# Expert numbers of a double tile loaded one job ahead, and the weight split moved in front of the row scaling

**Trace summary.** One profiled execution on the slowest core, in us unless ns is written; L12 is line 12 of the kernel. 1 busy time (PEld: TensorE's weight loads), 2 busy tenths in 40 slices (PEclk: granted clock), 3 DMA queues, 4 the chain that ended last, 5 costly groups with the idle time before them and its releaser, 6 DMA issues.

```text
span 324.9 us, 10613 instructions
## 1 busy us (share of the span) xinstructions
PE 294.6 (91%) x3513; PEld 245.6 (76%) x3513; DVE 239.3 (74%) x581; ACT 192.6 (59%) x560; POOL 194.0 (60%) x222
## 2 busy tenths in 40 slices
PE   8698989999989778999998999979999799989960
PEld 7457778899879677888787877968779687887830
DVE  4658998888988987887786686857767678856440
ACT  2442467767555726866675857757667658755520
POOL 3376798997775127257564576546775546762443
PEclk9999999999999979999999999999999999999995
DMA  7799999999999963326454254633464234545233
GB/s 247 244 323 417 405 418 414 401 415 407 344 391 373 383 220 95 68 51 82 71 82 70 49 82 73 91 61 67 67 94 77 49 68 70 95 73 59 26 40 34
DMA packets 48441, 57.64 MB, mean 177 GB/s; under 512 B 22232, under 2 KB 42560, under 8 KB 46208
## 3 DMA queue, kind: packets, MB, share of 16 engines
q0 software_dynamic: 8896, 25.84, 30.6%
q1 hardware_dynamic: 34144, 27.69, 28.3%
q10 hardware_dynamic: 5344, 3.37, 3.3%
HBM read 42.93 MB, written 9.76 MB: 162 GB/s over the span
## 4 chain that ended last, share of the span: by engine, by line
PE 26%; issue 24%; POOL 18%; DVE 14%; ACT 9%; ACTq 4%; DVEq 2%; DMA 2%; POOLq 1%
PE ps L1306 9%; ACT w_parts L934 4%; POOL sel L565 4%; PE ps L1321 4%; DVE sel L1804 3%; POOL w_parts L565 3%; POOL w_parts L597 2%; POOL sel L597 2%; ACT sel L987 2%; PE ps L1097 2%; DVE xn L1845 2%; DVE xn L1848 2%; PE ps L1010 2%; PE ps L1322 2%; DVE sel L1806 2%
## 5 line engine op out<-in xcount | busy, mean ns | idle before, releaser
L1306 PE MATMUL ps<-sel,w_parts 128*128 128x128 f16 (+1 forms) x1824 | 131.5, 214 | 1.4 <-issue 0.8
L1306 PEld LDWEIGHTS ps<-sel,w_parts 128*128 x1824 | 110.9, 98 | 28.9 <-issue 3.1
L677 POOL DMA_INDIRECT out<-sel x34 | 54.2, 1595 | 69.9 <-DMA out<-sel 26.4
L987 ACT ACTIVATE sel<-ps,b1T 128x128 f32<-128x128 f32 (+1 forms) x304 | 79.2, 375 | 6.5 <-PE ps L1306 4.9
L1321 PE MATMUL ps<-w_parts,sel 128*128 x210 | 78.3, 379 | 0.2 <-DVE sel L1806 0.2
L1791 DVE SCALAR_TENSOR_TENSOR w_parts<-w_parts (+1 forms) x32 | 39.2, 1227 | 31.9 <-ACT w_parts L934 25.1
L1322 PE MATMUL ps<-w_parts,sel 128*128 x210 | 57.2, 272 | 0.0
L669 POOL DMA_INDIRECT sel<-tokens_split,sel x34 | 38.9, 1143 | 20.6 <-DVE sel L1749 10.9
L1806 DVE SCALAR_TENSOR_TENSOR sel<-sel 128x512 f16<-128x512 f32 x68 | 47.1, 692 | 2.3
L968 ACT ACTIVATE sel<-xn,sel 128x256 f32<-128x256 f32 x30 | 15.3, 508 | 40.6 <-DVE xn L1848 37.4
L934 ACT ACTIVATE w_parts<-w_parts (+1 forms) x32 | 33.5, 1049 | 9.0 <-issue 5.7
(11 more groups left out here) (257 smaller groups left out, 491.3 us busy)
## 6 DMA issues: line engine op xcount, KB each, us to landing
w_parts<-in_L_ffn_w SPq DMA_DIRECT2D x16, 1024.0 KB
out<-xs SPq DMA_DIRECT2D x16, 128.0 KB
tokens_split<-xsplit ACTq DMA_DIRECT2D x13, 128.0 KB
xs<-in_x ACTq DMA_DIRECT2D x2, 512.0 KB, 6.8
xs<-in_x SPq DMA_DIRECT2D x2, 512.0 KB, 7.5
near_rows<-w_parts SPq DMA_DIRECT2D x4, 256.0 KB, 9.3
xs<-in_L_ffn_b SPq DMA_DIRECT2D x1, 1024.0 KB
sel<-tokens_split,sel POOLq DMA_INDIRECT x34
```

What stands on the lines that cost most here:

```text
L677: pool.indirect_dma_start(out_rows, bass.IndirectOffsetOnAxis(column, 0), y_sb[q % 4][rows, :], None, compute_op=ALU.add).then_inc(s["scat ...
L987: silu = act.activation(h32[n][:, cols], ps_h[n][:, cols], ACT.Silu, bias=own[:, c:c + 1], scale=1.0 / (X_SCALE * W_SCALE))
L1306: mm = pe.matmul(ps_h[n][:, to], w, xT[n][:, a, side * wide:side * wide + wide], start=(i == 0), stop=(i == len(products) - 1))
```

**Starting point.**

| | before |
|---|---|
| median of three runs | 329.94 us (327.1 to 330.24) |
| the profiled execution | 326.77 us, span 324.9 us |
| PE busy | 294.6 us (91%) |
| DVE busy | 239.3 us (74%) |
| ACT busy | 192.6 us (59%) |
| POOL busy | 194.0 us (60%) |
| PE busy from 150 to 200 us | 48.69 us |
| PE busy from 200 to 250 us | 48.31 us |
| PE busy from 250 to 300 us | 47.55 us |

**Task.**

```python
def _L0_ffn_ref(x, gate_w, w1, b1, w2, b2):        # x (4, 512, 256), w1 (8, 256, 1024), w2 (8, 1024, 256)
    gate_probs = jax.nn.softmax(jnp.einsum('bsh,eh->bse', x, gate_w), axis=-1)
    top_v, top_i = jax.lax.top_k(gate_probs, 2)
    onehot = jax.nn.one_hot(top_i, E, dtype=x.dtype)
    comb_w = jnp.einsum('bsk,bske->bse', top_v, onehot)
    out = jnp.zeros_like(x)
    for e in range(E):
        h = jax.nn.silu(jnp.einsum('bsh,hf->bsf', x, w1[e]) + b1[e])
        y = jnp.einsum('bsf,fh->bsh', h, w2[e]) + b2[e]
        out = out + y * comb_w[..., e:e + 1]
    return out
```

**Modification.** Where two registers were loaded one by one, one register load now fills both: for the experts of a double tile (GpSimd, ScalarE, VectorE) and for the places of a weight unit (ScalarE, VectorE, at every fourth unit). VectorE loads the double tile's two numbers at the end of that tile's own job, and no longer in front of the bias addition one job later. ScalarE makes the high part of the weight unit before it scales the rows of the job before last, not after.

```diff
--- before.py
+++ after.py
@@ -377,10 +377,15 @@
             n = JOBS[q][1]
             return eng.value_load(tile_e[0:1, n:n + 1], min_val=0, max_val=E - 1)
 
-        def expert_in_pair(eng, q, i):
-
-            rank = 2 * JOBS[q][1] + i
-            return eng.value_load(order_i[0:1, rank + 1:rank + 2], min_val=1, max_val=E) - 1
+        def pair_registers(eng, name):
+
+            return [eng.alloc_register(f"{name}_{i}") for i in range(2)]
+
+        def experts_in_pair(eng, registers, q):
+
+            rank = 2 * JOBS[q][1]
+            eng.reg_load(registers, order_i[0:1, rank + 1:rank + 3])
+            return [eng.snap(r, min_val=1, max_val=E) - 1 for r in registers]
 
         def turned(eng, q):
 
@@ -408,9 +413,11 @@
 
             rank, j = u // 4, u % 4
             if j == 0:
-                places[:] = [eng.value_load(order_i[0:1, r:r + 1], min_val=1, max_val=E) if r else 0
-                             for r in (rank, rank + 1)]
-            before_, own = places
+                registers = pair_registers(eng, f"unit_{rank}") if rank == 0 else places[2]
+                eng.reg_load(registers, order_i[0:1, rank:rank + 2])
+                places[:] = [eng.snap(registers[0], min_val=1, max_val=E) if rank else 0,
+                             eng.snap(registers[1], min_val=1, max_val=E), registers]
+            before_, own, _ = places
             return own * 4 + (j - 2), before_ * 4 + j if j < 2 else own * 4 + (j - 4)
 
         def flag(eng):
@@ -681,13 +688,14 @@
                 tokens_gathered(q)
             pool.wait_ge(s["rt"], RT_LIST)
             tiles = tile_count(pool)
+            pair_of = pair_registers(pool, "pool_pair")
 
             def moe(q, k, live):
                 if live(1):
                     with filled(pool, tiles, q + 1):
                         column = list_column(q + 1)
                         if is_pair(q + 1):
-                            e = [expert_in_pair(pool, q + 1, i) for i in range(2)]
+                            e = experts_in_pair(pool, pair_of, q + 1)
                             turned(pool, q + 1)
                             for i in range(2):
                                 product = pool.tensor_tensor(slot_w[:, at(weight_column(q + 1, i))],
@@ -974,7 +982,7 @@
                     n = k % 2
                     with filled(act, tiles, q):
                         if is_pair(q):
-                            experts, wide = [expert_in_pair(act, q, i) for i in range(2)], HALF
+                            experts, wide = experts_in_pair(act, pair_of, q), HALF
                         else:
                             experts, wide = [expert_at(act, q)], P
                         biases = [b1T[:, bass.ds(e * FC, FC)] for e in experts]
@@ -987,10 +995,10 @@
                                 silu = act.activation(h32[n][:, cols], ps_h[n][:, cols], ACT.Silu, bias=own[:, c:c + 1],
                                                       scale=1.0 / (X_SCALE * W_SCALE))
                             silu.then_inc(s["silu_ok"], 1)
+                if 0 <= q < UNITS - 4:
+                    split_weights(q + 4)
                 if live(-2) and q < ALWAYS:
                     rows_scaled(q - 2)
-                if 0 <= q < UNITS - 4:
-                    split_weights(q + 4)
                 if q == 0:
                     act.wait_ge(s["from_ps"], 1)
                     act.activation(e_from[:, :], ps_from[0:E, 0:1], ACT.Copy).then_inc(s["from_ok"], 1)
@@ -999,6 +1007,7 @@
 
             act.wait_ge(s["rt"], RT_LIST)
             tiles = tile_count(act)
+            pair_of = pair_registers(act, "act_pair")
             expert_steps(moe, 2, 2)
 
 
@@ -1795,6 +1804,12 @@
                 split_weights(u)
             tiles = tile_count(dve)
             expert_of = [dve.alloc_register(f"own_expert_{n}") for n in range(4)]
+            pair_of, pair_bias = pair_registers(dve, "dve_pair"), []
+
+            def own_biases(q):
+
+                pair_bias[:] = [b2T[:, bass.ds(e * KC, KC)].rearrange("p (j o) -> p j o", o=1).to_broadcast([P, KC, HALF])
+                                for e in experts_in_pair(dve, pair_of, q)]
 
             def halves(q, n, h):
 
@@ -1829,6 +1844,8 @@
                         halves(q + 1, m, 0)
                 if q + 1 < ALWAYS and live(-1):
                     (pair_out if is_pair(q - 1) else rows_out)(q, k, m)
+                if live(0) and is_pair(q):
+                    own_biases(q)
 
             def rows_out(q, k, m):
 
@@ -1850,13 +1867,11 @@
             def pair_out(q, k, m):
 
                 sides = ps_y[m].rearrange("p (j a r) -> p a j r", j=KC, a=2)
-                own = [b2T[:, bass.ds(expert_in_pair(dve, q - 1, i) * KC, KC)].rearrange("p (j o) -> p j o", o=1)
-                       .to_broadcast([P, KC, HALF]) for i in range(2)]
                 dve.wait_ge(s["y_ps"], q)
                 wait(dve, "y_ok", q - 2)
                 for i in range(2):
                     rows = rows_of_half(i)
-                    low = v.scalar_tensor_tensor(out=y_turn[m][:, :, rows], in0=own[i], scalar=H_SCALE * W_SCALE,
+                    low = v.scalar_tensor_tensor(out=y_turn[m][:, :, rows], in0=pair_bias[i], scalar=H_SCALE * W_SCALE,
                                                  in1=sides[:, 1, :, rows], op0=ALU.mult, op1=ALU.add)
                 low.then_inc(s["y_low_ok"], 1)
                 wait(dve, "y_low_ok", q)
```

**Estimate beforehand.** From 135 us on TensorE was taken to bound the kernel, so only its three waits before transposes (4.6 us) could move the end. Terms 3.2 + 0.7 = 3.9 us took 329.9 to 326.0 us, range 323.6 to 328.6 in 8 of 10.

**After the run.** Change in run time: -1.5%.

The kernel with the change took 323.13 us (median of four runs, 322.14 to 324.47), the kernel before beside it 329.56 us (327.10 to 330.24): ratio 0.985, with an interval of 0.9805 to 0.9895. The profiled execution took 323.13 us with a span of 321.3 us, where that of before had 326.77 and 324.9. The median lies 0.5 us under the low end of the range forecast (323.6); the ratio that was forecast, 326.0/329.94 = 0.988, lies in the interval.

What follows compares the result with a forecast made beforehand.

Steps and rivals of the forecast that it cites:

- The step that failed: Sum of gains on TensorE's waits before double tiles' transposes: 3.2 + 0.7 = 3.9 us, of 4.6 us waited.
- The second term: ScalarE's split ahead of row scaling, plus one register load for two: 0.7 us for both.
- the first: VectorE's register loads moved one job earlier, from in front of the bias addition: about 3.2 of TensorE's 4.6 us go.
- The rival: ScalarE's split outlasts its idle time where unit registers load; scaling 0.7 us late, 4.9 us lost, 331.6 us; no chance given.

**Why the prediction was right in direction and in the waits, and too small.**

**The main cause.** TensorE runs nearly without a pause through the experts' jobs, and had 4.6 us of waits left: three double tiles (jobs of 64 rows of each of two experts) whose sum VectorE delivered too late for the transposes that follow it. The change removes all of them. In the stretch from the first expert product to the last double tile's transposes TensorE has the same 2384 matmuls and nearly the same busy time (164.55 and 164.28 us), and the stretch shrank from 170.53 to 165.85 us, by 4.68. Delaying the sums again, with extra work on VectorE, brought 7.4 us of such waits back, and the kernel took 333.23 us in place of 323.13. This part of the forecast, that only these waits count and that they go to the end, held.

**The step that failed** is the way the gain was added up: 3.2 us for taking VectorE's register loads out from in front of its bias addition, and 0.7 us for the new order on ScalarE (weight split ahead of row scaling) and the joint register loads together, 3.9 us in all, where 4.6 us of waits went. Two things were wrong in it.

- The second term was mis-sized, and the first was too small. With the order on ScalarE alone, and VectorE's two loads left in front of its bias addition, all 4.6 us went (323.97 us). With only the loads for a weight unit's places made joint 3.1 us went (325.83 us). With VectorE's numbers loaded one job ahead alone 4.2 us went (324.96 us) where 3.2 had been counted, and with all register loads as in the change but the old order all 4.6 (323.44 us).
- The terms don't add. VectorE was late by 1.3 to 1.7 us at each of three double tiles, and each edit alone wins most of that or more, except the weight units' loads at the second tile (0.4 us). What the second edit wins beyond the first only makes VectorE earlier than it need be: with the whole change the first sum ends 1.30 us before TensorE asks for it.

**Why VectorE was late at all** had not been asked. VectorE and ScalarE ran in a closed round before: VectorE's sum, ScalarE's scaling, ScalarE's split, VectorE's split, the next halves, the next sum. ScalarE waited 28.2 us for VectorE's sums and VectorE 23.4 us for ScalarE's splits between 135 and 295 us. A round took 4.91 us, but 6.0 to 6.6 us in every fourth job, where registers were loaded for a unit; TensorE's job takes 5.28. Four such rounds come to about 21.2 us (3 x 4.91 + 6.48, an estimate) against 21.1 of TensorE, so there was next to nothing to win back lateness with. The split ahead of the scaling breaks the round (those waits are 1.1 and 1.8 us after). The joint register loads cut the long round to 5.5 to 5.9 us, so that with the old order four rounds come to about 20.3 us.

How far the round carries is shown only in part. With the units' loads alone made joint, TensorE's waits at the three double tiles fell from 1.31, 1.69 and 1.63 us to none that the profile lists, 1.29 and 0.25. At the first tile these loads stand in the same step of VectorE as the sum, so they act on it at once. At the third they lie two steps earlier, and that lateness was still there at the sum. At the second they lie three steps earlier and mattered little; there the two loads in front of the bias addition (1.13 us of idle time) count. So that lateness was carried on by the round rests on one double tile of one trace, and on the sums above; beyond that it is argued.

**The rival**, a scaling held up by the split in front of it, with 331.6 us, did not happen: ScalarE's own wait is now for TensorE (33.7 us before its Silu between 135 and 295 us), so it has time for both.

**What stays open.** The kernel before was measured on three occasions, with medians of 329.56 us (4 runs), 327.54 (7) and 328.20 (13); against these the change's 323.13 us is 6.4, 4.4 and 5.1 us less, and only the first of them was taken beside it. The forecast was 3.9 us. The profiled spans differ by 3.6 us, of which the stretch gives 4.68 less and the routing ahead of it and the tail together 1.08 more. The 24 runs of the kernel before spread over 3.6 us (326.65 to 330.24), and nothing here tells what makes them differ. So the stretch explains 4.7 us; that the first comparison shows more, and that the median fell just under the range forecast, isn't explained. The differences between the partial edits are of the size of their spread, so they are told apart by their waits and not by their medians.

**What to carry to other kernels.**

When the busiest engine stands still for a fixed few microseconds in all, that sum is the most that any set of edits can win there: price each edit as if it were alone, then cap the sum, for edits that bring the same engine forward overlap. And where an engine is late by a us, look not only at what stands right in front of it, but at the round in which it hangs: if that round is about as long as the busiest engine's job, there is little to make lateness good with, and what shortens the round some jobs ahead can pay back at the late point. Here register loads two steps ahead took 1.4 us off one wait, and those three steps ahead 0.4 us off another. The Trainium skill (Perfetto Trace Analysis, Optimization Strategies) advises, where the matmul engine idles for others, to speed up those that block it; here the block was VectorE, and moving ScalarE's split ahead brought its sums forward as well as moving its own loads did.

**What the runs showed of the hardware.**

- One register load of a number took VectorE 0.313 us, and 0.213 us more for the two register instructions that came with it (medians), so about 1.05 us for two. One load of two registers for a unit's places took 0.536 us (median, 0.520 to 0.923) and 0.047 us behind it; the four loads of a double tile's numbers, also two registers each, took 0.524 to 1.026 us. The Trainium skill (Runtime: NRT & Kernel Launch, Instruction fetch mechanics) gives about 200 ns per register for loads from HBM; the second number added 0.22 us here, from SBUF (0.536 - 0.313).
- Waits of 1.69 and 1.63 us of TensorE left its granted clock at 1.00 in the kernel before (200 to 220 and 240 to 260 us). With the sums delayed three waits of 1.66 to 1.72 us did so too, while after the one of 2.32 us it fell to 0.50 for some 3.4 us (1.7 us of work lost at half the clock). This was seen once. A wait that grows can so cost more than itself.
